# Routing of a mixture of experts, moved from a stage of its own into the loop of the attention ahead of it

**Profile.** How to read it: one execution, slowest core, us unless ns; L and a number is a source line. 1 busy time by engine, 2 the same in 40 slices (tenths; PEclk the granted TensorE clock), 3 DMA queues, 4 the chain that set the end, 5 groups by cost and what they waited for, 6 DMA issues and landing times. The chain is left out here.

```text
span 2319.8 us, 48142 instructions
## 1 busy us (share of the span) xinstructions
PE 1883.2 (81%) x13823; PEld 1718.4 (74%) x13823; DVE 1481.8 (64%) x3836; ACT 1470.2 (63%) x4394; POOL 1145.8 (49%) x1396
## 2 busy tenths in 40 slices
PE   2699999999999999981999953999999822239990
PEld 2599999999999999970899951777777622239990
DVE  3577778787878787873455544676676555546661
ACT  1588888887888888860777733667666410036760
POOL 2233335454545455456365654334334147758885
PEclk9799999999999999995999976999999855569995
DMA  9999900000000000001766643000000211147767
GB/s 205 158 162 156 155 12 16 5 17 6 14 8 12 11 11 11 11 14 34 233 221 219 211 138 84 1 1 0 0 0 0 70 65 50 50 129 239 238 204 222
DMA packets 197782, 196.90 MB, mean 85 GB/s; under 512 B 17902, under 2 KB 168837, under 8 KB 197456
## 3 DMA queue, kind: packets, MB, share of 16 engines
q1 hardware_dynamic: 163120, 152.23, 27.5%
q0 software_dynamic: 17696, 33.89, 4.6%
q10 hardware_dynamic: 16768, 8.39, 1.6%
HBM read 119.20 MB, written 81.29 MB: 86 GB/s over the span
## 5 line engine op out<-in xcount | busy, mean ns | idle before, releaser
L1021 POOL TENSOR_TENSOR a_probs<-a_exps,a_rsums 128x512 f32<-128x512 f32 x256 | 266.1, 1039 | 403.8 <-DVE a_rsums L919 395.6
L892 ACT ACTIVATE a_exps<-a_p_scores,a_negmax 128x128 f32<-128x128 f32 x1024 | 364.8, 378 | 1.5 <-DVE a_negmax L923 1.5
L777 PE MATMUL a_p_scores<-a_kvT,a_queries 128*128 128x128 f32 x2048 | 271.8, 276 | 0.0
L2060 POOL TENSOR_TENSOR a_key_heads<-a_keys,a_head_mask 128x512 f32<-128x512 f32 x128 | 133.3, 1042 | 250.5 <-PE a_p_scores L1900 234.3
L777 PEld LDWEIGHTS a_p_scores<-a_kvT,a_queries 128*128 128x128 f32 x2048 | 252.8, 193 | 0.0
L928 DVE TENSOR_TENSOR a_probsT_lo<-a_p_probsT,a_probsT_hi 128x512 fp32r<-128x512 f32 x256 | 177.1, 692 | 76.2 <-ACT a_probsT_hi L877 74.6
L892 ACT ACTIVATION_READ_ACCUMULATOR a_exps<-a_p_scores,a_negmax 128x1 f32 x1024 | 220.8, 216 | 0.0
L923 DVE TENSOR_REDUCE a_negmax<-a_p_scores 128x4 f32<-128x512 f32 x256 | 174.6, 682 | 56.1 <-PE a_p_scores L777 50.2
L877 ACT CAST a_probsT_hi<-a_p_probsT 128x512 fp32r<-128x512 f32 x256 | 151.4, 591 | 80.6 <-PE a_p_probsT L786 80.0
L935 DVE TENSOR_TENSOR a_attended_lo<-a_p_attended,a_attended_hi 128x512 fp32r<-128x512 f32 x256 | 177.0, 691 | 4.5 <-ACT a_attended_hi L884 2.2
L860 ACT COPY a_queries<-a_p_queries 128x512 f32<-128x512 f32 x256 | 157.5, 615 | 23.4 <-PE a_p_queries L736 23.4
(11 more groups left out here) (339 smaller groups left out, 5866.9 us busy)
## 6 DMA issues: line engine op xcount, KB each, us to landing
m0x_weights<-m_weights_dram SPq DMA_DIRECT2D x71, 514.5 KB, 3.3
rows_dram<-a_blank SPq DMA_DIRECT2D x64, 520.0 KB, 11.8
m1x_weights<-m_weights_dram SPq DMA_DIRECT2D x71, 384.0 KB, 3.6
m0x_rows<-rows_dram SPq DMA_DIRECT2D x71, 130.0 KB, 2.1
m1x_rows<-rows_dram SPq DMA_DIRECT2D x71, 130.0 KB
m0c_pairs<-pairs_dram SPq DMA_DIRECT2D x32, 256.0 KB, 4.7
m1c_pairs<-pairs_dram SPq DMA_DIRECT2D x32, 256.0 KB, 6.2
ctx_sb<-in_ctx_dram ACTq DMA_DIRECT2D x8, 512.0 KB, 15.7
```

What stands on the lines that cost most here:

```text
L777: last = nc.tensor.matmul(p_scores[u % 2][:, i, :], queries[:, 4 * half + i, b, :, :], kvT[j][:, b, :, :], start=True, stop=True)
L892: last = nc.scalar.activation(exps[u % 2][:, i, :], p_scores[u % 2][:, i, :], ACT.Exp, bias=negmax[u % 2][:, i:i + 1], accum_out=sums[u % ...
L1021: nc.gpsimd.tensor_tensor(probs[us % 2][:], exps[us % 2][:], rsums[us % 2][:].unsqueeze(2).broadcast_to([P, 4, P]), ALU.mult).then_inc(pro ...
```

**Starting point.**

| | before |
|---|---|
| time, median of 3 | 2327.83 us (2324.65 to 2329.01) |
| profiled execution: its own time, its span | 2321.56 us, 2319.8 us |
| busy: PE, DVE, ACT, POOL | 1883.2, 1481.8, 1470.2, 1145.8 us |
| share of the span: PE, DVE, ACT, POOL | 81%, 64%, 63%, 49% |
| the 128 scatters of routing 1 on POOL | 126.6 us busy |
| attention 1, mean granted clock of TensorE between 1500 and 1700 us | 1.00 |
| routing 1, the same between 1880 and 2050 us | 0.50 |

**Reference program.**

```python
    x = x + jnp.tanh(g_xattn[0]) * _L0_xattn_ref(ctx_1024, _layernorm(x), ...)
    x = x + jnp.tanh(g_ffn[0]) * _L0_ffn_ref(_layernorm(x), ...)
    x = x + jnp.tanh(g_xattn[1]) * _L1_xattn_ref(_layernorm(x), ctx_1024, ctx_1024, ...)   # 16 heads of 8
    x = x + jnp.tanh(g_ffn[1]) * _L1_ffn_ref(_layernorm(x), wg, w1, w3, w2)
    ...
    def _L1_ffn_ref(hidden_states, wg, w1, w3, w2):
        router_logits = x @ wg.T
        probs = jax.nn.softmax(router_logits, axis=-1)
        topk_w, topk_idx = jax.lax.top_k(probs, 2)
        topk_w = topk_w / jnp.sum(topk_w, axis=-1, keepdims=True)
        ...                                    # 8 experts, y = w2(silu(w1 x) * w3 x)
        return (sum over the two experts of weight * y)
```

**Change tried.**

`route` is removed; `StreamedRouting` takes its work in 8 rounds of 8 tiles inside attention 1's loop. The class gets a ring of 3 buffers for rows and slots, a count of its own for the steps of the layer norm's factors, and a way that runs the Newton steps on VectorE and the normalising of both copies of a row on ScalarE. The pieces of a round are spread over three groups; in odd groups the front of one round and the late part of the round before share a group. From group 5, unit 3 on, GpSimd issues one scatter in each unit. The loop of attention 1 is no hardware loop any more: groups -2 to 21 are written out for each engine (the last one before was 16). The turned weights of experts 1 are made ahead of attention 1.

```diff
 # build()
+        router_1 = sb("m1_router", [P, E1])
+        with stage_semaphores(nc) as stage_sem:
+            scratch_1 = expert_scratch_1(nc, stage_sem, w1_1, w3_1, w2_1, gate1, ident, router_1)
         with stage_semaphores(nc) as stage_sem, ExitStack() as inner:
             attention_1(nc, inner, stage_sem, wq1, bq1, wk1, bk1, wv1, bv1, wo1, bo1,
-                        x_sb, ctx_sb, ident, gates, stats, mean, rstd, tmp)
-        with ExitStack() as inner:
-            experts_1(nc, inner, sem, gate1, w1_1, w3_1, w2_1, ...)     # scratch, then route
+                        x_sb, ctx_sb, ident, gates, stats, mean, rstd, tmp, router_1, consts, rows_dram, tables)
+        experts_1(nc, sem, scratch_1, consts, tables, rows_dram, pairs_dram, x_sb, ident, stats, out)
 # attention_1()
+    routing = StreamedRouting(nc, ..., p_turn[:], router, None, 0.0, gates, 3,
+                              consts, rows_dram, tables, x_sb, stats, ident, ring=3, on_scalar=True)
-    def over_groups(engine, steps):
-        for g in range(-2, 2):
+    def over_groups(steps):
+        for g in range(-2, NM + 6):
             steps(g, g % 2)
-        with engine.Fori(1, NM // 2 - 1) as it:
-            for j in range(2):
-                steps(2 * it + j, j)
-        for g in range(NM - 2, NM + 1):
-            steps(g, g % 2)
+    def round_at(g, lag):
+        h, odd = divmod(g - lag, 2)
+        return h if odd == 0 and 0 <= h < routing.ROUNDS else None
 # TensorE, in unit u of group g
                 if u == 0 and nxt:
...
+                    if round_at(g, 4) is not None:
+                        pe.wait_ge(routing.xT_ready, 2 * round_at(g, 4) + 2)
+                    if round_at(g, 5) is not None:
+                        pe.wait_ge(routing.step_done, routing.at(round_at(g, 5), "place", 1))
...
                 if u == 5 and exists(g - 1, NM):
...
+                    if round_at(g, 4) is not None:
+                        pe.wait_ge(routing.step_done, routing.at(round_at(g, 4), "pick", 1))
...
+                front, back = round_at(g, 3), round_at(g, 4)
+                if front is not None and u in (6, 7):
+                    pe.wait_ge(stream_ready, streams_done(g))
...
+                    routing.turn(pe, front, u - 6)              # 4 transposes
+                if back is not None and u == 4:
...
+                    routing.logits(pe, back)                    # 8 matmuls of 8 columns
+                if back is not None and u == 7:
+                    pe.wait_ge(stream_ready, streams_done(g))
+                    routing.places(pe, back)                    # 9 small bf16 matmuls
 # ScalarE
+                if front is not None and u in (5, 6):
+                    routing.normalise_on_scalar(act, front, 0, u - 5)      # 4 tiles
+                if front is not None and u in (6, 7):
+                    routing.take_turned(act, front, u - 6)
+                if back is not None and u in (3, 5):
+                    routing.normalise_on_scalar(act, back, 1, (u - 3) // 2)
+                if back is not None and u == 6:
+                    routing.exponents(act, back)
 # GpSimd
+    SENT_FROM = 5 * GU + 3
+                if round_at(g, 4) is not None and u == 5:
+                    routing.number(pool, round_at(g, 4))
+                sending, n = divmod(GU * g + u - SENT_FROM, 2 * routing.TILES)
+                if 0 <= sending < routing.ROUNDS:
+                    if n == 0:
+                        routing.payload_complete(pool, sending)
+                    routing.scatter(pool, sending, n)
+        over_groups(steps)
+        routing.all_sent(pool)
 # VectorE
+                front, back, late = round_at(g, 3), round_at(g, 4), round_at(g, 5)
+                if late is not None and u == 0:
+                    routing.find_slots(vec, late)               # 3 steps
+                if front is not None:
+                    if u == 0:
+                        vec.wait_ge(stats_written, 2 * (front + 1))
+                    if u in (0, 1):
+                        routing.factors(vec, front, u)          # 4 and 5 steps
+                    if u in (2, 3, 4):
+                        routing.newton_on_vector(vec, front, u - 2)   # 3, 3 and 4 steps
+                if late is not None and u in (1, 2):
+                    routing.weigh(vec, late, u - 1)             # 4 and 2 steps
+                if back is not None:
+                    if u == 4:
+                        routing.take_logits(vec, back)
+                    if u in (4, 5, 6):
+                        routing.pick(vec, back, u - 4)          # 5, 6 and 2 steps
+                    if u == 7:
+                        routing.take_places(vec, back)
+        routing.begin_on_vector(vec)
+        over_groups(steps)
+        routing.make_tables(vec)
 # StreamedRouting, new methods
+    def newton_on_vector(self, vec, h, part):
+        v, n, to = self.nc.vector, 10 + 3 * part, self.rstd if part == 2 else self.root
+        self.factor(vec, h, n, v.tensor_tensor(self.square[:], self.root[:], self.root[:], ALU.mult))
+        self.factor(vec, h, n + 1, v.tensor_tensor(self.square[:], self.square[:], self.minus_half[:], ALU.mult))
+        self.factor(vec, h, n + 2, v.scalar_tensor_tensor(to[:], self.square[:], 1.5, self.root[:], ALU.add, ALU.mult))
...
+    def normalise_on_scalar(self, act, h, k, half):
+        act.wait_ge(self.factor_done, self.FACTORS * (h + 1))
+        if exists(h - self.ring, self.ROUNDS):
+            act.wait_ge(*self.sent_before(h))
+        for t in range(4 * half, 4 * half + 4):
+            last = self.nc.scalar.activation(self.payload(h)[:, t, k, 0:D], self.x_sb[:, self.TILES * h + t, :], ACT.Identity,
+                                             scale=self.rstd[:, t:t + 1], bias=self.recentre[:, t:t + 1])
+        last.then_inc(self.filled, 1)
```

More of the change, by code:

```diff
@@ L118, in __init__ @@
         self.WEIGHTS = 7 if sum_eps else 6
[L119 removed]
+        self.STEPS = self.PICK + self.PLACE + self.WEIGHTS
         self.INIT = 2
+        self.ring, self.on_scalar = ring, on_scalar
+        if on_scalar:
+            self.FACTORS, self.recentre = self.FACTORS + 10, sb("r_recentre", [P, T])
         self.mean, self.gap, self.spread_var, self.arg, self.minus_half = (sb("r_" + n, [P, T]) for n in ("mean", "gap", "spread_var", "arg", "minus_half"))
         self.root, self.square, self.rstd, self.three_halves = (sb("r_" + n, [P, T]) for n in ("root", "square", "rstd", "three_halves"))
[L123 to L124 removed]
+        self.normed, self.xT = sb("r_normed", [P, 5 if on_scalar else T, D]), sb("r_xT", [P, T * P])
+        self.payloads = [sb(f"r_payload{i}", [P, T, 2, PW]) for i in range(ring)]
         self.ids, self.stride = sb("r_ids", [P, T, 2], I32), sb("r_stride", [P, T, 2], I32)
@@ L136, in __init__ @@
         self.one = sb("r_one", [P, 1])
-        self.slots = sb("r_slots", [P, T, 2], U32)
+        self.slot_ring = [sb(f"r_slots{i}", [P, T, 2], U32) for i in range(ring)]
+        self.factor_done = sem("r_factor_done")
         self.step_done, self.newton_done, self.const_done = sem("r_step_done"), sem("r_newton_done"), sem("r_const_done")
@@ L152, in step, with factor, payload, sent_before @@
         vec.wait_ge(self.step_done, self.at(h, part, n))
+    def factor(self, vec, h, n, instruction):
+        instruction.then_inc(self.factor_done, 1)
+        vec.wait_ge(self.factor_done, self.FACTORS * h + n)
+    def payload(self, h):
+        return self.payloads[0 if self.ring == 1 else h % self.ring]
+    def sent_before(self, h):
+        return (self.sent[0], 32 * self.TILES * h) if self.ring == 1 else (self.sent[h % self.ring], 32 * self.TILES * (h // self.ring))
+    def all_sent(self, pool):
+        for i in range(self.ring):
+            pool.wait_ge(self.sent[i], 32 * self.TILES * ((self.ROUNDS - 1 - i) // self.ring + 1))
+    def slots(self, h):
+        return self.slot_ring[0 if self.ring == 1 else h % self.ring]
     def begin_on_vector(self, vec):
@@ L164, in factors @@
         m_even, v_even, m_odd, v_odd = (self.stats[:, tiles, c] for c in (1, 2, 4, 5))
+        if self.on_scalar and half == 0 and exists(h - 1, self.ROUNDS):
+            vec.wait_ge(self.filled, 4 * h)
         if half == 0:
-            self.step(vec, h, "factors", 1, v.tensor_tensor(self.mean[:], m_even, m_odd, ALU.add))
-            self.step(vec, h, "factors", 2, v.tensor_tensor(self.gap[:], m_even, m_odd, ALU.subtract))
-            self.step(vec, h, "factors", 3, v.tensor_tensor(self.spread_var[:], v_even, v_odd, ALU.add))
@@ L169, in factors @@
-            self.step(vec, h, "factors", 4, v.tensor_scalar(self.mean[:], self.mean[:], 0.5, None, ALU.mult))
-        else:
[L171 to L174, removed]
+            self.factor(vec, h, 1, v.tensor_tensor(self.mean[:], m_even, m_odd, ALU.add))
@@ new lines, in factors @@
+            self.factor(vec, h, 2, v.tensor_tensor(self.gap[:], m_even, m_odd, ALU.subtract))
```

(54 more changed lines are left out.)

264 lines of the change are left out of this document (27 added, 237 removed).

**Outcome.** The kernel now needs 3.0% less time.

| | before | after |
|---|---|---|
| time, median of 4 runs each, on the same chip | 2326.63 us (2324.65 to 2329.01) | 2257.34 us (2249.29 to 2261.57) |
| ratio, with its 95% interval | | 0.9700 (0.9677 to 0.9722) |
| profiled execution: its own time, its span | 2321.56 us, 2319.8 us | 2249.29 us, 2247.5 us |

A forecast was written before the change was run, and what follows sets the result against it. The prediction took GpSimd's scatters to pace the bare routing stage and TensorE to limit the loop. 2328 us, less 148 gained, plus 55 lost in the loop (35 work, 20 stall), gave 2235 us, range 2195 to 2272.

The forecast's parts named there:

- The bare stage shrinks from 198 to about 50 us, a gain of 148: Routing between attention 1 and its experts, paced by GpSimd's scatters: 43 scatters remain, 198 us shrink to about 50.
- The weight stage only moves: Weight stage ahead of the routing, 1841.7 to 1863.2 us: its 21.5 us are only moved, with no gain.
- TensorE's own added work, 35 us for eight rounds: Attention 1's loop: logits and transposes, 16.5 and 10.6 us in attention 0, cost 35 us with places and gaps.
- VectorE's stalls in the first three units of odd groups, 20 us: Attention 1's loop: 7, 9 and 5 steps exceed VectorE's spare 1 us per unit; 2 to 3 us stall a round.
- the price of a step: VectorE in the loop: some 43 small steps a round at about 0.25 us, 86 us in all.
- Scatters fit GpSimd's idle time: Attention 1's loop: one scatter per unit from group 5, unit 3, fits GpSimd's idle time (busy 38 of 100 us).
- No term for the clock: Attention 1's loop: the 55 us loss holds 35 us of TensorE work and 20 us of stall, nothing for clock.
- The strongest way to slower: Attention 1's loop: chained steps and shared bank hold TensorE in every unit, ending above 2340 us; slower at 0.02.

**Why the prediction was right in its direction and 22 us short.**

The cause of the outcome: the 128 scatters, which GpSimd sends every 1.28 us, stood bare between attention 1 and experts 1, and the change puts most of them under the attention's loop. With all of the routing in the loop but every scatter behind it, the end of the attention to the first expert load took 158.0 us against 58.0 with the scatters in the loop, and the kernel took 2340.8 us: no gain was left (the kernel before took 2330.5, 2321.1 to 2335.0, on that chip). What the loop pays back is 69.2 us: the 14 groups of the attention from its second output addition to its sixteenth ("the loop"; a group is 8 units of 64 tokens) took 335.1 us before and 404.3 after. The 69.2 us have three parts: 29.8 us of TensorE's own new work, 27.6 us of more waiting, nearly all of it for VectorE, and 11.8 us of lower clock.

**The bare stage shrinks from 198 to about 50 us, a gain of 148.** Right in kind, 7 us too much. From the last output addition of the attention to the first expert load the kernel before took 222.1 us; 22.75 us of that moved ahead of the attention, and 58.0 are left, so the gain was 141.4 us. The sum had 43 scatters left after the last group, at 1.28 us each, and let 12 us of them run side by side with the drain. In the trace 11 more do go out beside the drain, as the sum had it, but the last 32 begin only at 1940.3 us, after GpSimd had stood for 13.6 us: the weights of round 6 leave VectorE at 1939.5 us, since the order of its steps puts that round's picking beside the drain (it begins at 1928.6 us, after VectorE waited 4.1 us for the logits) and mixes its late part with the first steps of round 7. So the 58.0 us are 9.2 us before the first of the 32, 41.3 us from the first to the last, and 7.5 us to the load. A chain was left out, not a price mis-sized: the 7.5 us from the last issue to the first load stand beside 6.8 us in the sum.

**The weight stage only moves.** Right: 21.5 us long before, and 1415.0 to 1437.0 us after, with the loop begun 22.75 us later.

**TensorE's own added work, 35 us for eight rounds.** Right. With the scatters behind the loop TensorE was busy 360.7 us at clock 0.99, against 330.9 before at 0.99: 29.8 us. But the loop holds the router matmuls and transposes of seven rounds only; the eighth round comes behind it. At the same rate eight rounds would take 34 us (an estimate, 29.8 x 8 / 7). The prices of the routing that already streams in attention 0 carried over.

**VectorE's stalls in the first three units of odd groups, 20 us.** Right in the engine, only in part right in the place, low in size. The idle time of TensorE grew from 4.2 to 31.8 us, and 26.2 us of the 31.8 are one wait, that for the bank that VectorE empties when it scales the heads. In odd groups, where the front of one round (the layer norm's factors) and the late part of the round before (slots and weights) meet, VectorE is busy 28.5 of 30.9 us and TensorE stands 4.5 us; in the even one shown it is busy 19.0 of 28.2 and TensorE stands 1.0. Two runs show that VectorE's routing steps are the cause. With the late part moved by one group, with the same instructions, TensorE's idle time was 21.7 us and the kernel took 0.9619 of the time of before (0.9582 to 0.9656) in place of 0.9700 (0.9677 to 0.9722). With the ten Newton steps left out it was 22.3 us. With both, and no scatters in the loop, it was 17.4.

The step that failed here is the place. The prediction counted stalls only in units 0 to 2 of odd groups, which get 7, 9 and 5 steps, and put all other units at nothing. Behind those three units TensorE waited 9.3 us, about half of the 17.5 us that 20 us for eight rounds give for the seven rounds in the loop. It waited 8.6 us behind unit 4 of odd groups, which has four steps, and 6.2 us behind unit 5 of even groups, where six picking steps (the choice of the second expert) share a unit with the output addition. So it is partly luck that the term comes as near to the measured 27.6 us as it does. The runs agree: moving the late part and leaving out the Newton steps both take away the 8.6 us behind unit 4, so the two gains do not add up, and 4.7 to 6.2 us behind unit 5 of even groups stay in every changed kernel, since no run moved those steps.

The second thing that failed is the price of a step, outside of the units that the sum looked at. Its 1.2 to 2.2 us for 5 to 9 steps, by a mean of 0.25 us, held in those units: where TensorE waited, the seven steps of unit 0 were busy 1.6 to 2.2 us and the nine of unit 1 1.6 us. But the four steps of unit 4 were busy 3.1 us. Some steps of VectorE with two inputs got longer beside GpSimd. A stretch of the timeline of the changed kernel, start and duration in us, in one odd group:

```profile
1668.69 1.04 POOL L1902 TENSOR_TENSOR a_key_heads<-a_keys,a_head_mask 128x512 f32<-128x512 f32 x1
...
1668.80 0.97 DVE L213 TENSOR_TENSOR a_r_square<-a_r_root 128x8 f32<-128x8 f32 x1
...
1669.80 0.17 DVE L214 TENSOR_TENSOR a_r_square<-a_r_square,a_r_minus_half 128x8 f32<-128x8 f32 x1
...
1670.00 0.17 DVE L215 SCALAR_TENSOR_TENSOR a_r_rstd<-a_r_square,a_r_root 128x8 f32<-128x8 f32 x1
...
1670.20 1.82 DVE L217 SCALAR_TENSOR_TENSOR a_r_recentre<-a_r_mean,a_r_rstd 128x8 f32<-128x8 f32 x1
...
1670.94 1.05 POOL L1902 TENSOR_TENSOR a_key_heads<-a_keys,a_head_mask 128x512 f32<-128x512 f32 x1
...
1674.24 0.27 PE L1727 MATMUL a_p_heads<-a_values,a_expsT 128*128 128x34 f32 x1 [1.35 <-DVE a_heads L1943]
```

Four Newton steps on the same 8 numbers a lane take 0.97, 0.17, 0.17 and 1.82 us. The two long ones end as GpSimd's key heads end (0.04 us later at 1669.77, 0.03 later at 1672.02). VectorE comes to the next maximum of the scores at 1672.06 and to the heads behind it at 1673.62, and for these TensorE stands 1.35 us. How much of the 27.6 us is this lengthening, and how much the heaping of steps alone, no run separates: with the late part moved both went down together, and with no scatters in the loop the last of the four steps, the recentring step, fell from 1.82 to 0.95 us at the median and the waits behind unit 4 from 8.6 to 0.2 us, but those behind units 0 to 2 rose from 9.3 to 16.2 us. The sum of the prediction had taken GpSimd into account as an engine with idle time, not as one that stretches VectorE.

**Scatters fit GpSimd's idle time.** Right for the sum of the waits: with no scatter in the loop TensorE's idle time was the same 31.8 us, in other units. Behind the loop their order cost the 13.6 us above.

**No term for the clock.** This failed: 11.8 us. The same 2416 recorded matmuls of the loop took 372.4 us at a mean granted clock of 0.96 in the changed kernel, and 360.7 at 0.99 with the scatters behind it. In one odd group the same 177 instructions took 29.0 us at 0.89 and in another 26.4 at 1.00. The prediction took the 1.00 of a quiet stretch for the loop. What drops the clock is open: the kernel with the scatters behind has the same 31.8 us of idle time and 0.99, and the kernel with the late part moved, no Newton steps and the scatters behind has 17.4 us, no scatters in the loop, and 0.97. So neither the idle time alone nor the scatters explain it. Ahead of the drain at the attention's end the clock of four changed kernels fell to 0.50 fifteen times in all, for a few us each (1650.8 to 1654.8 us is one). Ten of the falls began within about 2 us behind a wait for the heads of 1.03 to 1.79 us, the other five at the end of the 16 router matmuls of a round, with no such wait. Neither is enough: in the changed kernel 11 of the 17 waits of 1.03 us or more had no fall behind them, and with the scatters behind the loop there was no fall at all ahead of the drain, with 14 such waits and seven rounds of router matmuls.

**Together.** Forecast -148 + 55 = -93 us; in the profiled executions -141.4 + 69.2 = -72.3 us within rounding. The 21 us between them are 7 of the tail, 8 of waiting, 12 of the clock, less 5 of TensorE's work, of which some 4 are the eighth round, which fell behind the loop. (By the medians the miss is 22 us: 2257.3 against 2235.)

**The strongest way to slower,** over 1.2 us lost in each of 128 units beyond the 55 us, did not come (128 x 1.2 = 154 us beyond 2235 would have been 2389 us, well above the 2340 that the sentence names): the whole loop of 14 groups, 112 units, lost 69.2 us, 0.6 us a unit, all terms together.

**What to carry to other kernels.**

When work of an idle engine is moved under a loop that another engine limits, price the small steps that come with it by the unit in which they fall, and every unit that gets some, not by the mean of the loop: VectorE was busy 66% of the span and 92% of two odd groups, and moving nine of its steps by one group, and the scatters with them, took 0.8% off the kernel. Four steps in one unit, two of them lengthened, cost about as much waiting (8.6 us) as 7, 9 and 5 in three others (9.3 us). Look at what is left behind the loop as a chain, too: part of the steps of the last rounds came behind the last group, and the engine that sends them stood 13.6 us for them. And keep a term for the limiting engine's clock in the range, even where the loop of before shows 1.00.

**What was unexpected of the hardware.**

- A VectorE step on 128x8 numbers that takes 0.17 us alone took up to 1.82 us beside GpSimd. Over the eight rounds the recentring step (L217) took 166, 1819 and 1820 ns at the least, the median and the most, the squaring step (L213) 166, 815 and 977. With no scatters in the loop the recentring step took 166, 950 and 960. Behind the attention's end, where GpSimd stands, the layer norm's steps take 0.17 us each and follow each other every 0.20 us. The Trainium skill, "SBUF — State Buffer", section "Who interferes with whom", says that a VectorE instruction with two inputs in SBUF contends with a GpSimd instruction that reads SBUF, and that the order of issue decides which of the two blocks. The trace agrees where the squaring step begins 0.11 us behind the key heads and ends with them (0.97 us). It does not show that order for the recentring step: its 1.82 us are longer than one key-heads instruction (1.05 us) and begin 0.74 us before it, while a scatter is issued, and still end with it. What held the step in those 0.74 us was not tried. A scatter by itself did not lengthen the step in the one case on record: behind the attention's end it took 0.17 us at 1940.71, inside a scatter's issue (1940.27 to 1941.24).
- The granted clock of TensorE fell within a loop in which it was 92% busy (372.4 of 404.3 us), to 0.89 over one whole group, and in 3 of the 4 other changed kernels to 0.97 or 0.98 over the loop. What went ahead of the falls is told above; no run shows what sets them off.
